# Two graph-attention layers on eight cores: single PSUM banks handed over per group, packed first operands, Prelu on ScalarE, averages per graph, and new orders on every engine

### Which function is being tuned?

```python
# x: (128 graphs, 64 nodes, 384), adj: (128, 64, 64) boolean, diagonal set
def layer0(x):                       # 6 heads of 64
    q, k, v = heads(x @ Wq + bq), heads(x @ Wk + bk), heads(x @ Wv + bv)
    scores = einsum('bhqd,bhkd->bhqk', q, k) / sqrt(64)
    probs = softmax(scores + where(adj, 0.0, -9e15)[:, None])
    return merge(einsum('bhqk,bhkd->bhqd', probs, v)) @ Wf + bf

def layer1(x):                       # 12 heads of 32
    h = einsum('bnd,ade->bane', x, W)
    th = tanh(h)
    attn = th @ w_src + swapaxes(th @ w_dst, 2, 3)
    attn = where(attn >= 0, attn, 0.2 * attn)
    attn = softmax(where(~adj[:, None], -999.0, attn))
    out = elu(merge(einsum('banm,bame->bane', attn, h) + b))
    gate = sigmoid(x @ H_w.T + H_b)
    return gate * out + (1.0 - gate) * x

x = layernorm(x + layer0(x))
x = layernorm(x + layer1(x))
```

### What was edited?

- PSUM becomes eight single banks with a table of their own; transposes, products, logits and their readers signal once for a group or bank.
- The first chunk's x and the weights wq and wk come in three packed loads, one for each block of the contraction, each with one contiguous run for a partition; the first q and k are accumulated in six banks, block by block as it lands. All other x and weight loads, and the stores, are laid out by partition on the host as well. The loads' order differs.
- The averages of the second layer are made for each graph alone: 48 matmuls a chunk (contraction 64, 33 columns; 96 instructions in a trace) in place of 24 (contraction 128, 66 columns; 48 instructions). They come out in token order, so one VectorE operation scales a group. The block-diagonal operand, its zeros and its ScalarE copies go; ScalarE copies h out of PSUM, and VectorE adds the bias into the values beside the ones.
- The leaky slope is one Prelu on ScalarE, a bank at a time (16 of 128x384); the VectorE maximum goes.
- The operands of the logits and of the gate's bias get 128 rows, the added ones zero.
- The last chunk's second normalisation and its store run by group.
- The order of steps is rewritten on all engines.

```diff
-    PAIR = {
-        "qk": (0, 2, 1, 0),
-        "v": (1, 3, 2, 0),
-        "s0": (0, 3, 0, 1),
-        "s0_flip": (0, 1, 2, 3),
-        "context0": (2, 3, 0, 2),
-        "wf": (1, 0, 3, 2),
-        "x1_flip": (1, 1, 0, 1),
-        "h": (3, 1, 1, 0),
-        "h_flip": (2, 3, 2, 2),
-        "terms": (2, 1, 1, 2),
-        "logits0": (1, 0, 1, 0),
-        "logits1": (3, 2, 2, 1),
-        "a1_flip0": (3, 0, 0, 0),
-        "a1_flip1": (2, 3, 1, 3),
-        "gate": (3, 2, 2, 0),
-        "pv1": (3, 3, 1, 0),
+    BANK = {
+        "first_q": ((0, 1, 2),),
+        "first_k": ((3, 4, 5),),
+        "qk": ((), (6, 3, 4), (4, 2, 7), (7, 1, 5)),
+        "v": ((7, 2), (5, 0), (4, 7), (3, 6)),
+        "s0": ((0, 1), (6, 7), (6, 2), (1, 3)),
+        "s0_flip": ((1, 3), (0, 5), (1, 7), (3, 7)),
+        "context0": ((5, 6), (6, 2), (2, 1), (1, 4)),
+        "wf": ((1, 3), (6, 5), (6, 2), (7, 6)),
+        "x1_flip": ((3, 0), (5, 4), (5, 2), (6, 1)),
+        "h": ((2, 0), (5, 3), (3, 5), (3, 7)),
+        "h_flip": ((1, 6), (0, 2), (4, 7), (6, 1)),
+        "terms": ((6,), (6,), (4,), (4,)),
+        "logits": ((1, 4, 7, 3), (4, 5, 2, 4), (3, 7, 6, 1), (0, 4, 6, 1)),
+        "a1_flip": ((1, 7, 6, 1), (5, 2, 0, 4), (7, 5, 3, 6), (5, 3, 2, 0)),
+        "gate": ((0, 2), (0, 3), (2, 0), (4, 6)),
+        "pv1": ((0, 2), (7, 5), (1, 7), (4, 5)),
     }
...
-        ones_rows = sb("ones_rows", [2, P], F32R)
+        ones_rows = sb("ones_rows", [P, P], F32R)
...
+        h_and_values = sb("h_and_values", [P, 2 * G * D + CHUNKS * G * H1 * E1])
+        h = [h_and_values[:, i * G * D:(i + 1) * G * D].rearrange("p (g n) -> p g n", n=D) for i in range(2)]
+        values = [h_and_values[:, 2 * G * D + i * G * H1 * E1:2 * G * D + (i + 1) * G * H1 * E1].rearrange("p (g a e) -> p g a e", a=H1, e=E1)
+                  for i in range(CHUNKS)]
...
-        sum_left = sb("sum_left", [RANK, P], F32R)
-        sum_right = sb("sum_right", [RANK, OWN, N], F32R)
-        a1 = per(2, "a1_", [P, J1, C])
+        sum_left = sb("sum_left", [P, P], F32R)
+        sum_right = sb("sum_right", [P, OWN, N], F32R)
+        a1_all = sb("a1", [P, 2, J1 * C])
+        a1 = [a1_all[:, i, :].rearrange("p (j t) -> p j t", t=C) for i in range(2)]
...
+        first_raw = a1_all[:, :, :].rearrange("p i n -> p (i n)").rearrange("p (k n) -> p k n", k=KT)
+        late = [p1T[:, :, :, :, :].rearrange("p g j h n -> p (g j h n)"), h_and_values[:, :],
+                h_and_values[:, KT * D:], z_all[:, :, :].rearrange("p i n -> p (i n)")]
         raws = {n: t[:, 0:KT * D].rearrange("p (k n) -> p k n", n=D) for n, t in zip(sources, late)}
-        bias_raw = h_all[0:2, 0, 0:D]
+        bias_raw = z_all[0:2, :, :].rearrange("p i n -> p (i n)")[:, KT * D:KT * D + D]
         bias_hi = th_and_el[0:2, 0, 0:D].bitcast(F32R)
-        x_raw = [t[:, :, :].rearrange("p g n -> p (g n)").rearrange("p (k t) -> p k t", t=C) for t in x1]
-        pairs = [ctx.enter_context(nc.psum_tensor(f"pair{i}", [P, 2, 512], F32)) for i in range(4)]
+        raws["wq"], raws["wk"] = first_raw[:, :, C:C + D], first_raw[:, :, C + D:C + 2 * D]
+        x_raw = [first_raw[:, :, 0:C]] + [t[:, :, :].rearrange("p g n -> p (g n)").rearrange("p (k t) -> p k t", t=C) for t in x1[1:]]
+        psum = [ctx.enter_context(nc.psum_tensor(f"bank{i}", [P, 512], F32)) for i in range(8)]
...
-                for b in range(2):
-                    pool.memset(h_blocks[half_of(b), :, 1 - b, :], 0.0).then_inc(s_ones_col, 1)
-                    pool.wait_ge(s_ones_col, 2 * b + 1)
-                    pool.memset(h_blocks[half_of(b), :, b, DH1:E1], 1.0).then_inc(s_ones_col, 1)
-                    pool.wait_ge(s_ones_col, 2 * b + 2)
+                for i in range(CHUNKS):
+                    pool.memset(values[i][:, :, :, DH1:E1].rearrange("p g a e -> p (g a) e"), 1.0).then_inc(s_ones_col, 1)
...
+            load_first(0)
+            load_first(1)
+            load_first(2)
+            load_weight("wv")
+            load_x(1)
             sp.dma_start(cols[:, :], columns).then_inc(s_cols_in, 16)
-            load_weight("wv")
+            sp.dma_start(bias_raw, gate_rows).then_inc(s_gate_bias_in, 16)
             load_rows(slice(0, 1), s_bv_in)
-            sp.dma_start(bias_raw, gate_rows).then_inc(s_gate_bias_in, 16)
-            load_x(1)
             sp.dma_start(adj[:, :], adj_heads).then_inc(s_adj_in, 16)
...
+            def store_group(c, g):
+                sp.wait_ge(s_res, 2 * c + g + 1)
+                sp.dma_start(out[c, :, g, :], z[c % 2][:, g, :]).then_inc(s_out[c], 16)
...
-            def h_beside_ones(c):
+            def h_plain(c, g):
                 if c == 0:
-                    act.wait_ge(s_ones_col, 4)
+                    act.wait_ge(s_split["wf"], 1)
+                    act.wait_ge(s_split["w1"], 1)
                 if c >= 2:
-                    act.wait_ge(s_pv1, c - 1)
-                act.wait_ge(s_h_sb, 2 * (c + 1))
-                for b in range(2):
-                    act.activation(h_ones[c % 2][half_of(b), :, :, b, 0:DH1].rearrange("p g a e -> p (g a) e"),
-                                   h[c % 2][half_of(b), :, :].rearrange("p g (a e) -> p (g a) e", e=DH1), ACT.Copy).then_inc(s_h_ones, 1)
+                    act.wait_ge(s_ht, 2 * (c - 2) + g + 1)
+                act.wait_ge(s_h, 2 * c + g + 1)
+                act.activation(h[c % 2][:, g, :], bank("h", c, g)[:, 0:D], ACT.Copy).then_inc(s_h_plain, 1)
...
-            def slope(c, part):
+            def leaky(c, i):
                 if c >= 2:
-                    act.wait_ge(s_t1, 2 * (c - 1))
-                act.wait_ge(s_logit, 2 * c + part + 1)
-                act.activation(a1_banks(c, part), logits_of(c, part), ACT.Copy, scale=ALPHA).then_inc(s_slope, 1)
+                    act.wait_ge(s_t1, 4 * (c - 2) + 2 * (i // 2) + 2)
+                act.wait_ge(s_logit, 4 * c + i + 1)
+                act.activation(a1_quarter(c, i), bank("logits", c, i)[:, 0:KT * P], ACT.Prelu, alpha=ALPHA).then_inc(s_lrelu, 1)
...
             def h_out(c, g):
                 if c == 0:
                     dve.wait_ge(s_b1_bf_in, 16)
-                    dve.wait_ge(s_gate_bias, 1)
-                if c >= 2:
-                    dve.wait_ge(s_ht, c - 1)
-                    dve.wait_ge(s_h_ones, 2 * (c - 1))
-                dve.wait_ge(s_h, 2 * c + g + 1)
-                dve.tensor_tensor(h[c % 2][:, g, :], bank("h", c, g)[:, 0:D], b1_rep, ALU.add).then_inc(s_h_sb, 1)
+                dve.wait_ge(s_h_plain, 2 * c + g + 1)
+                dve.tensor_tensor(values[c][:, g, :, 0:DH1], bank("h", c, g)[:, 0:D].rearrange("p (a e) -> p a e", e=DH1),
+                                  b1_rep.rearrange("p (a e) -> p a e", e=DH1), ALU.add).then_inc(s_h_sb, 1)
...
-            def leaky(c, part):
-                dve.wait_ge(s_slope, 2 * c + part + 1)
-                dve.tensor_tensor(a1_banks(c, part), a1_banks(c, part), logits_of(c, part), ALU.max).then_inc(s_lrelu, 1)
...
-            def denominators(c):
+            def kept_x1(c, g):
+                dve.wait_ge(s_x1t, 2 * c + g + 1)
+                dve.wait_ge(s_gate_sb, 2 * c + g + 1)
+                dve.scalar_tensor_tensor(x1[c][:, g, :], gate[c][:, g, :], -3.0, x1[c][:, g, :], ALU.add, ALU.mult).then_inc(s_kept, 1)
+            def denominators(c, g):
                 dve.wait_ge(s_pv1, c + 1)
-                for g in range(G):
-                    dve.reciprocal(rec1[c % 2][:, g, :, :], averages(c, g)[:, :, :, DH1]).then_inc(s_rec1, 1)
+                dve.reciprocal(rec1[c % 2][:, g, :], averages(c, g)[:, :, DH1]).then_inc(s_rec1, 1)
             def average(c, g):
                 if c >= 2:
                     dve.wait_ge(s_out[c - 2], 16)
+                if c == 0 and g == 0:
+                    dve.wait_ge(s_split["hw"], 1)
                 dve.wait_ge(s_rec1, 2 * c + g + 1)
-                for b in range(2):
-                    for half in range(2):
-                        dve.tensor_tensor(z[c % 2][half_of(b), g, :].rearrange("p (s h e) -> p s h e", h=2, e=DH1)[:, :, half, :],
-                                          averages(c, g)[half_of(half), :, b, 0:DH1],
-                                          rec1[c % 2][half_of(half), g, :, b].unsqueeze(2).broadcast_to([N, J1, DH1]), ALU.mult).then_inc(s_avg, 1)
+                dve.tensor_tensor(z[c % 2][:, g, :].rearrange("p (a e) -> p a e", e=DH1), averages(c, g)[:, :, 0:DH1],
+                                  rec1[c % 2][:, g, :].unsqueeze(2).broadcast_to([P, H1, DH1]), ALU.mult).then_inc(s_avg, 1)
...
+            def z_moments_of(g):
+                c = LAST
+                dve.wait_ge(s_bn2, 2 * c + g + 1)
+                dve.bn_aggr(moments[1][c % 2][:, g, :], stats[1][c % 2][:, g, :]).then_inc(s_mv2, 1)
             def result(c, g):
-                dve.wait_ge(s_rstd2, c + 1)
+                dve.wait_ge(s_rstd2, c + 1 if c < LAST else LAST + g + 1)
...
+            low_tile("wq", 0)
```

(208 more changed lines are left out.)

752 lines of the change are left out of this document (408 added, 344 removed).

### What does the profiler show before the change?

How to read it: one execution, slowest core, us unless ns; L and a number is a source line. 1 busy time by engine, 2 the same in 40 slices (tenths; PEclk the granted TensorE clock), 3 DMA queues, 4 the chain that set the end, 5 groups by cost and what they waited for, 6 DMA issues and landing times.

```text
span 171.4 us, 3256 instructions; the slowest of 8 cores (164.6 to 171.4 us)
## 1 busy us (share of the span) xinstructions
PE 131.3 (77%) x1272; PEld 118.2 (69%) x1272; DVE 121.1 (71%) x224; ACT 78.3 (46%) x142; POOL 64.0 (37%) x68
## 2 busy tenths in 40 slices
PE   6696079999999887998997899996677399983000
PEld 6595079998999867997984897875466378773000
DVE  0650544969446927966469968996999996789982
ACT  3554381653512532257418217865856641660400
POOL 8600459659999333220021150303022362043210
PEclk9999957999999999999999699999999955899755
DMA  4887999400000000000000100000011000002022
GB/s 120 215 197 168 278 331 288 168 4 0 6 0 6 2 0 4 0 0 9 18 0 0 27 0 0 4 11 11 11 51 58 0 0 0 4 2 92 0 92 92
DMA packets 9315, 9.72 MB, mean 57 GB/s; under 512 B 1154, under 2 KB 9156, under 8 KB 9300
## 3 DMA queue, kind: packets, MB, share of 16 engines
q1 hardware_dynamic: 9300, 9.52, 19.0%
HBM read 7.74 MB, written 1.77 MB: 55 GB/s over the span
## 4 chain that ended last, share of the span: by engine, by line
PE 36%; DVE 25%; POOL 15%; issue 7%; DMA 6%; ACT 4%; SPq 4%; POOLq 0%; DVEq 0%; ACTq 0%
PE pair L1004 10%; PE pair L1005 9%; PE pair L1006 9%; DMA adj<-adj_heads 6%; DVE z L823 5%; POOL x_token L377 4%; PE pair L1021 3%; PE pair L1148 2%; DVE z L851 2%; SPq L252 2%; DVE stats L842 2%; DVE a L799 2%; POOL s L371 2%; POOL s L367 2%; DVE a L794 2%
## 5 line engine op out<-in xcount | busy, mean ns | idle before, releaser
L399 POOL TENSOR_TENSOR a<-a,max 128x768 f32<-128x768 f32 x8 | 12.7, 1592 | 31.7 <-DVE max L804 31.7
L1004 PE MATMUL pair<-wv_hi,xh 128*128 128x384 f32 x24 | 9.3, 389 | 7.0 <-DVE wv_lo L685 7.0
L823 DVE TENSOR_TENSOR z<-pair,rec 64x192 f32<-64x192 f32 x32 | 11.4, 355 | 0.9
L1004 PE MATMUL pair<-xh,wq_hi 128*128 128x256 f32 x36 | 10.5, 293 | 1.8 <-DVE wq_lo L681 1.8
L1004 PE MATMUL pair<-wf_hi,ch 128*128 128x384 f32 x24 | 9.0, 374 | 2.6 <-DVE cl L758 2.6
L508 ACT ACTIVATE h_ones<-h 64x768 f32<-64x768 f32 x8 | 6.9, 861 | 8.0 <-DVE h L732 5.6
L534 ACT ACTIVATE a<-a 128x768 f32<-128x768 f32 x8 | 6.7, 841 | 8.0 <-POOL a L399 8.0
L409 POOL TENSOR_TENSOR variance<-moments,eps_last 128x2 f32<-128x2 f32 x4 | 1.0, 251 | 24.9 <-DVE moments L847 24.9
L1004 PEld LDWEIGHTS pair<-wv_hi,xh 128*128 128x128 f32 x24 | 5.3, 222 | 7.2 <-DVE wv_lo L685 7.2
L1004 PE MATMUL pair<-hw_hi,xh 128*128 128x384 f32 x24 | 10.2, 425 | 0.0
L1005 PE MATMUL pair<-xl,wq_hi 128*128 128x256 f32 x36 | 10.1, 281 | 0.0
(11 more groups left out here) (129 smaller groups left out, 447.6 us busy)
## 6 DMA issues: line engine op xcount, KB each, us to landing
x<-x_feat SPq DMA_DIRECT2D x4, 384.0 KB, 10.2
x_token<-x_tok SPq DMA_DIRECT2D x4, 384.0 KB, 11.3
out<-z SPq DMA_DIRECT2D x4, 384.0 KB, 2.5
a<-wq SPq DMA_DIRECT2D x3, 192.0 KB, 5.8
a<-wk SPq DMA_DIRECT2D x3, 192.0 KB, 6.1
p1T<-wv SPq DMA_DIRECT2D x1, 576.0 KB, 8.7
h_ones<-wf SPq DMA_DIRECT2D x1, 576.0 KB, 10.5
h_ones<-w SPq DMA_DIRECT2D x1, 576.0 KB, 10.6
```

The source lines that it names most:

```text
L399: pool.tensor_tensor(a1_blocks(c, part), a1_blocks(c, part), over_nodes(max1_blocks(c, part), OWN // 2), ALU.subtract).then_inc(s_sub1, 1)
L823: dve.tensor_tensor(z[c % 2][half_of(b), g, :].rearrange("p (s h e) -> p s h e", h=2, e=DH1)[:, :, half, :], averages(c, g)[half_of(half), ...
L1004: pe.matmul(out_ap, lh, rh, start=(bias is None and k == 0), stop=False)
```

### How long did it take before?

| | us |
|---|---|
| time, median of 3 runs | 172.09 (171.52 to 173.28) |
| span of the profiled execution (slowest core, 5) | 171.4 |
| spans of the eight cores | 164.6 to 171.4 |
| TensorE matmul busy | 131.3 |
| VectorE busy | 121.1 |
| ScalarE busy | 78.3 |
| GpSimd busy | 64.0 |

### What was expected?

The prediction took waits for data at the start, TensorE in the middle and VectorE from 110 us as limits. 172.1 - 5 - 8 - 1 leaves 158.1; a little from the half-clock stretch gives 157.5 us, range 151 to 166.

### Did it help?

Faster: a run takes 13.1% less time than it did.

| | before | after |
|---|---|---|
| time, median, us | 171.81 (170.17 to 173.28) | 151.12 (148.12 to 159.34) |
| ratio, undisturbed executions | | 0.869 (0.855 to 0.883) |
| spans of the cores in the profiled execution, us | 164.6 to 171.4 | 143.0 to 150.3 |
| granted clock, median of the cores | 0.91 | 0.97 |
| TensorE, VectorE, ScalarE, GpSimd busy, slowest core (5, then 6), us | 131.3, 121.1, 78.3, 64.0 | 130.0, 104.4, 73.4, 61.2 |

The ratio makes it 149.3 us for 171.8, 22.5 us less.

A forecast was written before the change was run, and what follows sets the result against it.

The forecast's parts named there:

- 8 us for the late stretch: From 110 us on, where VectorE sets the pace: its shorter list gains 8 us, before TensorE and the hand-overs limit.
- the full middle gives nothing: Middle of the kernel, where TensorE is nearly full: no gain, while the new orders bring new stalls.
- 10 us of these to lie behind 110 us: VectorE sheds about 14.6 us; some two thirds, 10 us, fall behind 110 us, and 8 were counted.
- The start: Between 12 and 20 us: packed loads and q and k accumulated as blocks land bring the first scores some 5 us forward.
- The 2.9 us of zeros on GpSimd: On the chain at the start: GpSimd loses 2.9 us of zeros, with no separate term in the sum.
- about the same time: Average matmuls on TensorE: more and smaller ones, taking about the same time.
- The clock: Half-clock stretch, granted clock 0.74: a busier TensorE may shorten it, a little more gain, from 158.1 to 157.5 us.
- The end: End of the kernel: the last two results and the store overlap by group, 1 us.
- The strongest rival: Middle: in-order engines wait on single banks, TensorE's lower clock lasts longer, near 176 us; slower by over 1%: chance 0.05.

### Why the prediction had the direction right and the size wrong

The forecast was 157.5 us, 14.6 us of gain, with 151 us as the lowest; the change took the kernel from 171.8 to 149.3 us by the ratio of 0.869, 22.5 us. The direction and the place held, the size didn't.

**The main cause.** Two parts of the change carry the gain together: VectorE's shorter list, and the new orders with their single banks, hand-overs and zero rows. VectorE's list cut alone in the kernel before (Prelu on ScalarE, averages made for each graph) gave 5.4 us (ratio 0.969). All the rest of the change, with VectorE's work put back, gave 6.9 us (ratio 0.960). Both gave 22.5 us (ratio 0.869). So without the shorter list 15.6 us of the gain are lost, and without the rest 17.1. The whole is some 10 us more than the sum of the halves. Up to 5 us of that may be the price of the smaller average matmuls, which both halves pay; the rest is what the halves give only together, a size that the intervals of the ratios (0.011 to 0.014 to either side) leave uncertain by some 4 us.

Most of the gain lies between the first and the last average matmuls of the second layer, 47.7 us before and 33.3 after. Before, VectorE was busy 42.3 us of it and TensorE 38.8, so each left little room to the other alone. With VectorE's list cut alone the stretch took 43.8 us, TensorE busy for 38.4 of them. With the rest alone it took 41.3 us, VectorE busy for 37.7. With both, TensorE is busy 30.8 and VectorE 30.0 of 33.3 us. TensorE has less to do there because the new order makes the gate's products of one chunk ahead of the first averages, where TensorE had gaps (24.5 of 26.9 us busy before, all of 27.0 after), and because the zero rows save it 2.7 us in this stretch (30.8 us busy for 33.5 without them).

**Hand-overs for each group keep this order from stalling.** With those of the changed kernel made for a whole chunk again, and not one operation added, its four least disturbed cores took 156 to 159 us in place of 143 to 144, and its median was 168.5 us. Three of those waits alone, TensorE's for the first layer's result and for h, cost 7 to 8 us. But this loss lies mostly between the first scores and the first averages, where that kernel takes 86.9 us, the changed one 75.9 and the kernel before 78.1, and where the change had gained only 2.2 us. Between the first and the last averages it is 1.6 us. So the hand-overs are a condition of the gain, and how much of it is theirs stays open: neither they nor the new banks were tried under the old orders.

**The step that failed: 8 us for the late stretch, with the new orders at nothing.** The forecast counted VectorE's shorter list there as 8 us, "since TensorE and the hand-overs limit soon after", and left the orders and hand-overs at zero on the side of the gain, only as a risk of stalls. The limit it named was there: under the old orders the shorter list won 3.9 us between the first and the last averages (1.6 on the mean of the eight cores). But the same change lifts this limit, and the stretch gave 14.4 us (13.0 on the mean). That "the full middle gives nothing" nearly held as a time, with 78.1 us from the first scores to the first averages and 75.9 after. It missed that the middle's gaps could take work from the late stretch.

**VectorE's shorter list: the sizes held, the reading of its worth did not.** The operations came out as costed: 8 of 546 ns for the averages (550 was forecast), 32 of 355 before, and the 7.6 us of the maximum gone. The forecast took 10 us of these to lie behind 110 us; 30 of the 32 operations and five of the eight maxima did, which makes it 11.3. It then counted 8 us. Alone, in the kernel before, the list gives 5.4 us; in the changed kernel, put back, it costs 15.6 us by the ratios (uncertain by some 3), about as much as it lasts. VectorE's time is worth one thing while TensorE's work and the hand-overs hold the kernel anyway and another when they don't, so neither figure is "the" worth of the list.

**The start: right in amount, the reason half right.** The forecast gave 5 us to packed loads and to q and k accumulated by block. The first scores moved from 25.0 to 19.8 us on the mean of the eight cores (27.3 to 19.9 on the cores read closest). With the old layout of inputs the changed kernel had its first scores 2.2 us later and lost 1 to 3 us. The rest is order: q and k of the first chunk were done at 14.9 us before and at 14.2 after, and what went is the gap behind them, 7.4 us on one core and 3.2 on another, in which VectorE stood at the adjacency mask with the halves of wv behind it in its list. And an early start is worth nothing by itself: with it alone in the kernel before (ratio 1.003), the first scores came at 20.1 us, ScalarE then stood before the gate's weight until 28.5 us, and the end didn't move. In the changed kernel the 5.2 us are kept and grow to 8.4 at the first averages, because the waits behind the first one have moved too. The 2.9 us of zeros on GpSimd, which the forecast named but gave no term, were dropped too in the kernel with VectorE's list cut alone; from the first scores to the terms of the first chunk seven of its cores took 48.6 to 50.1 us in place of 50.4 to 53.0. The zeros may be the reason, but weren't tried alone.

**TensorE: "about the same time" missed.** The average matmuls of a chunk take 2.9 us in place of 1.6, some 5 us over the kernel. That was made up for by the zero rows, which the forecast left out: without them the changed kernel takes about 4 us more.

**The clock.** The forecast had a little from it. Between 130 and 150 us the granted clock was 0.74 before, 1.2 GHz in part of the stretch (0.50 between 140 and 145 us) and 2.4 GHz in the rest, behind a gap in which TensorE waited for the softmax of the third chunk; after the change it was 1.00 up to 130 us, when the last averages were running. What the lower clock costs shows between cores of one kernel. From the first to the last averages the changed kernel took 33.3 us at a clock of 1.00 and 36.4 at 0.91, and the one with VectorE's list cut alone 43.8 at 1.00 and 48.2 at 0.86. The kernel before ran there at 0.86 to 0.96. So some 3 us of the 14.4 are the clock's by this estimate. They come with the new fill, and weren't tried without it.

**The end: right in size, wrong in reason.** One us was forecast for work and store split by group; behind the start of the last averages the kernel takes 15.0 us in place of 16.7. But with VectorE's list cut alone, and nothing split, it takes 14.7. The shorter list is enough to explain it, and the split isn't seen to add anything.

**The strongest rival** of the forecast, new stalls on single banks and a longer half clock ending near 176 us, didn't come about. With hand-overs for a whole chunk the same order came close to it: 168.5 us, with clocks of 0.84 to 0.94.

### What carries over to other kernels?

Where two engines are both nearly full in one stretch, lightening one of them gives little, and so does moving the other's work away; price the two together, and don't enter a new order of steps at zero. Compare windows laid between the same steps and not between the same times, since a window of fixed times holds other work after the change. Where several engines run in-order lists, moving one wait gives nothing until the next wait of the same list is moved too: follow the list on to the next load or bank before you count a shift. And a test that takes one part out of the changed kernel shows what the rest needs; only putting the part alone into the kernel before shows what it gives there.

### What did the runs show of the hardware?

A matmul with few rows was dear beside full ones. The two-row matmul of the gate's bias and its neighbours took 0.40 us more than with 128 rows of which 126 are zero, and with 24 such matmuls a core (8 of two rows and 16 of 52) the kernel was about 4 us longer. The weight loads of the logits had 1.3 us of idle time that the profile puts to no other engine with 52 rows, and none with 128. The Trainium skill, TensorEngine Tiling (Array Packing), Key Properties, says that "Changing tiling mode (not just tile) drains the TensorE". If a matmul of two rows among those of 128 is such a change, which no run here tells apart from other reasons, the trace agrees, with 0.10 to 0.19 us added to each of the three steps around it.

VectorE operations were stretched while GpSimd worked. In the changed kernel a 2x384 operation with operands in SBUF took 2.98 us and ended 0.4 us behind GpSimd's 2.68 us subtraction, which had started 0.1 us ahead of it (before the change it took 0.60 us on core 0, with GpSimd idle, and 2.18 us on core 4, where it again ended 0.4 us behind one of GpSimd's); it stood on the chain, with the normalised second group behind it (core 5, VectorE, then GpSimd):

```profile
49.33 2.98 DVE L751 SCALAR_TENSOR_TENSOR gate_bias<-th_and_el,low_row,z 2x384 fp32r<-2x384 f32 x1
52.24 0.46 DVE L831 TENSOR_SCALAR x<-x,moments,rstd 128x384 f32<-128x384 f32 x1
```

```profile
49.22 2.68 POOL L366 TENSOR_TENSOR w_lo<-h_and_values,w_hi 128x1152 fp32r<-128x1152 f32 x1
```

The Trainium skill, SBUF — State Buffer, Who interferes with whom, says that a VectorE instruction with two SBUF inputs contends with a GpSimd instruction that reads SBUF; the trace agrees, with the 2.98 us beside the 2.68.

Prelu, Exp, Tanh, Relu and Copy ran in one kernel with a single load of ScalarE's tables, 1.28 us at the start, and Prelu took the 499 ns of a copy of the same size.
